# One comparison of VectorE issued ahead of the mask operations instead of behind them

**Trace summary.** One profiled execution on the slowest core, in us unless ns is written; L12 is line 12 of the kernel. 1 busy time (PEld: TensorE's weight loads), 2 busy tenths in 40 slices (PEclk: granted clock), 3 DMA queues, 4 the chain that ended last, 5 costly groups with the idle time before them and its releaser, 6 DMA issues.

```text
span 898.7 us, 33404 instructions
## 1 busy us (share of the span) xinstructions
PE 862.9 (96%) x14676; PEld 854.5 (95%) x14676; DVE 708.4 (79%) x1258; ACT 561.8 (63%) x994; POOL 311.4 (35%) x593
## 2 busy tenths in 40 slices
PE   5688999999999999999999999999999999999997
PEld 5578999999999999999999999999999999999996
DVE  6897777878787877878787877878787877878676
ACT  4575886657666676757666676757666676777101
POOL 3564334224232424224132424224132424232323
PEclk9689999999999999999999999999999999999999
DMA  7999999796988979796998979796997979770133
GB/s 139 146 202 109 109 114 101 78 105 72 104 98 82 98 79 98 78 105 74 103 99 81 97 79 100 77 106 75 101 101 78 99 78 101 75 82 8 39 77 83
DMA packets 52017, 83.76 MB, mean 93 GB/s; under 512 B 10464, under 2 KB 18720, under 8 KB 51616
## 3 DMA queue, kind: packets, MB, share of 16 engines
q0 software_dynamic: 33792, 67.11, 76.2%
q1 hardware_dynamic: 16880, 13.47, 5.3%
q10 hardware_dynamic: 1200, 1.05, 0.4%
HBM read 278.73 MB, written 4.23 MB: 315 GB/s over the span
## 4 chain that ended last, share of the span: by engine, by line
PE 87%; DVE 5%; ACT 2%; issue 1%; POOL 1%; POOLq 0%; DVEq 0%; ACTq 0%
PE psA L865 48%; PE psL L887 23%; PE psT L846 12%; PE psA L887 2%; ACT below L713 1%; DVE masks L538 1%; DVE below L529 1%; DVE masks L542 1%; DVE V L599 1%; PE psA L926 1%; POOL p L299 0%; DVE adj_ring L591 0%; PE psT L917 0%; PE psL L832 0%; DVE sums L551 0%
## 5 line engine op out<-in xcount | busy, mean ns | idle before, releaser
L713 ACT ACTIVATE below<-s_rows,t_column 128x512 int8<-128x512 f32 x768 | 485.2, 723 | 72.8 <-DVE masks L538 72.6
L865 PE MATMUL psA<-V,masks 128*128 128x130 f16 x8192 | 511.7, 221 | 12.4 <-DVE masks L542 12.4
L865 PEld LDWEIGHTS psA<-V,masks 128*128 128x128 fp8e4 x8192 | 479.7, 99 | 14.0 <-issue 10.4
L551 DVE TENSOR_TENSOR sums<-sums,psL 128x516 f32<-128x516 f32 x232 | 160.5, 692 | 133.2 <-issue 110.2
L887 PE MATMUL psL<-h,adj_ring 128*128 128x129 f16 x3712 | 248.5, 220 | 0.3 <-DVE sums L551 0.2
L887 PEld LDWEIGHTS psL<-h,adj_ring 128*128 128x128 fp8e4 x3712 | 219.6, 98 | 1.3 <-issue 0.7
L538 DVE TENSOR_TENSOR masks<-psT,below 128x1024 uint16<-128x1024 uint16 x256 | 175.6, 686 | 21.3 <-PE psT L846 14.1
L542 DVE TENSOR_TENSOR masks<-psT,masks 128x1024 uint16<-128x1024 uint16 x256 | 177.1, 692 | 8.9
L846 PE MATMUL psT<-ident,adj_ring 128*128 128x128 bf16 x2048 | 157.6, 220 | 0.0
L214 POOL DMA_DIRECT2D adj_ring<-adj x64 | 50.6, 790 | 263.7 <-PE psL L887 245.5
L529 DVE TENSOR_SCALAR below<-s_rows,neg_t_column 128x512 int8<-128x512 f32 x256 | 141.9, 555 | 0.0
(11 more groups left out here) (131 smaller groups left out, 421.3 us busy)
## 6 DMA issues: line engine op xcount, KB each, us to landing
adj_ring<-adj POOLq DMA_DIRECT2D x64, 1024.0 KB, 14.3
s_rows<-s_dram SPq DMA_DIRECT2D x2, 1536.0 KB, 18.8
xb<-x SPq DMA_DIRECT2D x16, 128.0 KB, 7.5
x_dram<-xb SPq DMA_DIRECT2D x16, 128.0 KB, 2.3
out<-adj_ring SPq DMA_DIRECT2D x8, 256.0 KB, 2.6
adj_ring<-x SPq DMA_DIRECT2D x2, 512.0 KB, 5.7
adj_ring<-x ACTq DMA_DIRECT2D x2, 512.0 KB, 6.2
s_rows<-s_dram SPq DMA_DIRECT2D x1, 768.0 KB, 8.6
```

The source lines that it names most:

```text
L551: dve.tensor_tensor(held, held, pair(v)[:, :, 0:GW], ALU.add).then_inc(added, 2)
L713: last = act.activation(G[:, u % GB, q, :, l], srow[:, rows], ACT.Sign, bias=tcol[:, tile:tile + 1])
L865: last = pe.matmul(psA[:, b, VW * k:VW * k + VW], mask[:, q, b * P:b * P + P, l], V[:, tile, VP * k:VP * k + VW], start=(c == 0 and q == 0 ...
```

**Timings so far.**

| what | value |
| --- | --- |
| time, median of 3 runs | 901.91 us (900.73 to 904.05) |
| time of the profiled execution | 900.73 us, span 898.7 us |
| TensorE busy | 862.9 us, 96% |
| VectorE busy | 708.4 us, 79% |
| ScalarE busy | 561.8 us, 63% |
| GpSimd busy | 311.4 us, 35% |
| chain that ended last | TensorE 87%, VectorE 5% |

**Computes.**

```python
h = maximum(layernorm(x), 0)
Wh = h @ W                                        # 8192 x 64
e = (Wh @ a1)[:, None] + (Wh @ a2)[None, :]
e = leaky_relu(e, 0.2)
att = softmax(where(adj > 0, e, -9e15), axis=1)
x = x + elu(att @ Wh)

h = maximum(layernorm(x), 0)
deg = adj.sum(axis=0)
agg = einsum('ji,jd->id', adj, h)
x = x + relu(agg @ U.T / deg[:, None])
```

**Patch.** VectorE's `below(u + 2)` moves within the loop's iteration from behind `masks(u + 1)` to ahead of the parts of V and of `masks(u + 1)`, directly behind `add`. No operation, size or semaphore changes.

```diff
                 if LAG < u <= HELD + LAG:
                     add(u - LAG - 1)
+                if u + 2 < NU:
+                    below(u + 2)
                 if u + 2 < NV:
                     v_part(u + 2)
                 if u + 1 < NV:
...
                 if u + 1 < NU:
                     masks(u + 1)
-                if u + 2 < NU:
-                    below(u + 2)
                 if u >= US:
                     post(u // US - 1, u % US)
```

**Estimate beforehand.** The prediction took TensorE to bound the kernel: 901.9 us + 0 in the steady part + 0 to 1 us at the start gave about 902.2 us, with a range of 899.8 to 905.2 us.

**After the run.** The edit cost 0.67% of the run time.

The changed kernel takes 908.58 us (median of 7 runs, 906.13 to 909.48) against 902.73 us for the kernel before in the same rounds (7 runs, 899.96 to 904.37). The ratio is 1.0067, with a 95% interval of 1.0052 to 1.0082: slower by 5.9 us. The profiled execution took 909.89 us, its span is 907.9 us.

The account below looks back on a forecast made before the run.

Parts of the forecast that it names:

- TensorE bounds the steady part, and masks are ready 1.34 us early: Steady unit: masks end at 406.05, the attend needing them starts at 407.39, so TensorE would not wait for them.
- TensorE waits for masks in the first units only, and from 88 us on never: Attend's waits for VectorE's masks: 12.4 us in nine waits, all placed where parts of V are still made.
- A comparison ahead of the masks costs 0.48 to 0.58 us of slack, at most 1.04 us: Steady units: the moved comparison would leave some 0.8 us of the masks' slack, or 0.3 us if stretched; 0 us lost.
- The strongest way to slower: Four units of each of 14 row tiles: comparison stretched 0.2 us past the slack, adding 11 us; slower had 12%.
- TensorE never waits for the comparison, so having it earlier gains nothing: Whole loop: no work is removed and the comparison only moves within VectorE's cycle, so the gain is nothing.
- At the start up to 1 us: V stage, before sums begin at unit 28: one earlier comparison could delay the end once, by 0 to 1 us.

**Why the prediction missed the 5.9 us.**

The prediction was no change, 902.2 us in a range of 899.8 to 905.2 us; the kernel took 908.58 us against 902.73 us before. The main cause is one meeting per row tile. The moved VectorE comparison starts during GpSimd's issue of an adj load and ends only 0.30 us after GpSimd's 128x520 add behind that issue. It takes 1.88 us instead of 0.48 us, its masks come 0.51 us late, and TensorE loses that, once in each of 13 row tiles: 13 times 0.52 us is 6.8 us in the steady stretch. A gain of 1.3 us elsewhere hides part of it. With the comparison put ahead in that unit alone the kernel took 910.95 us; with it ahead everywhere but there, 902.16 us; with it ahead everywhere and GpSimd's add held back by about 1 us, 899.50 us, beside 902.79 us for the kernel before.

- *TensorE bounds the steady part, and masks are ready 1.34 us early.* Right. That slack also gives the price: 1.88 - 1.34 = 0.54 us of lateness, against 0.51 us seen.
- *TensorE waits for masks in the first units only, and from 88 us on never.* A misreading of the trace of before. Four of its nine waits lie later, before the sums begin and after they end: 0.22 and 1.18 us at 111.49 and 119.63 us, 0.22 and 1.19 us at 808.11 and 816.25 us, 2.8 us in all.
- *A comparison ahead of the masks costs 0.48 to 0.58 us of slack, at most 1.04 us.* This is the step that failed and made the miss: at the new place it took 1.88 us. The upper bound was taken from the longest comparison in a steady stretch of the kernel before, which was long because it met a 0.73 us GpSimd operation at the old place. That operation was over at 400.40 us, the comparison 0.28 us later. The bound belongs to what GpSimd does at the new place, and there lie a 0.74 us issue and a 1.12 us add, back to back. Both rows stood in the timeline of before, beside the mask operations, which they didn't slow. They had to be read as what the comparison would meet once it stood there.
- *The strongest way to slower: the comparison meets GpSimd's operations and is stretched past the slack, 0.2 us in four units of 14 row tiles, 913 us.* This was the mechanism, and it was given at most the 12% for slower. Its size was a guess: 0.52 us in one unit of 13 row tiles came out, 6.8 us and not 11 us.
- *TensorE never waits for the comparison, so having it earlier gains nothing.* Off by 1.3 us, by way of the waits that were misread. The reciprocal and the mean of the finished rows no longer stand behind the comparison, so ScalarE, on which the masks wait there, is done earlier where sums are absent. In the unit that waits longest TensorE's wait fell from 1.18 to 0.77 us. That gave back 0.77 and 0.56 us, 1.3 us in all. The sum is then 6.8 - 1.3 = 5.5 us, beside 5.9 us measured.
- *At the start up to 1 us.* Not resolved. With the comparison moved only in the iteration in which GpSimd clears the sums, the kernel took 903.34 us, ratio 0.9977 to 1.0026, and in its trace the 7.00 us memset that clears them held another comparison, one that wasn't moved. The 2.8 us that the traces of before and after differ by ahead of unit 12 stay within the scatter.

The Trainium skill, SBUF — State Buffer, section "SBUF: two separate sides", calls the port pair that VectorE shares with GpSimd "an exclusive lock, not a bandwidth split": of a VectorE operation in a 2-port mode and a GpSimd operation, whichever starts first holds it for the whole instruction. This trace agrees that one waits and the other keeps its length: the comparison ended 0.30 us after the add did, and the add kept its 1.12 us. By the profile's start times the comparison was first, by 0.46 us, and the add still went ahead of it. That the comparison runs in such a mode is not shown by a run here. The Trainium skill, VectorE: DVE Perf Modes, section "Why PSUM operands drop a tier", says that this 2-port mode needs both SBUF read ports and that an operand in PSUM rules it out. The masks read PSUM, and their longest of 256 took 693 ns in the changed kernel, beside 7909 ns for the comparison. That PSUM is the reason is not shown: the two also differ in operation and type.

Left open: whether the wide add alone, without the load issue ahead of it, would hold the comparison. By the rows, free of the issue it would end at 502.19 + 0.48 = 502.67, 0.02 us after the add's start. Other meetings in the traces speak against it. In the changed kernel a comparison starts at 116.21 us with no GpSimd operation under way, and a GpSimd operation of 128x256 starts 0.19 us later: the comparison keeps its 0.48 us, and the GpSimd operation takes 0.77 us where it took 0.60 us in the kernel before. So it is likely the issue that keeps the comparison waiting until the add comes. With the wide add itself no run shows this.

**What to carry to other kernels.**

Before a VectorE operation is moved within a loop, look up what GpSimd does at its new place in every iteration, and not only in a typical one. The comparison here, which reads and writes SBUF alone, was held there until GpSimd's back-to-back operations were over, while the masks and VectorE's add of the sums, which have an input in PSUM, kept their time. What the hold takes beyond the consumer's slack, once per meeting, is the price. Where such an operation has to stand there, GpSimd's work can be shifted instead: holding its add back by one wait took the whole loss away. Look also for small operations that stand behind the one that is moved: here they, and not the masks, brought the gain.

**What the hardware showed beyond what was expected.**

- GpSimd's issue of a load (0.74 us) held the comparison like an arithmetic operation did: with nothing but the issue beside it, it took 0.68 us instead of 0.48 and ended 0.24 us after it.
- A waiting comparison didn't get in between two GpSimd operations 0.02 us apart: started 0.46 us ahead of the second one, it was held through both (1.88 us).
- Which of the two is held can turn on a few hundredths of a microsecond. In the kernel before, 13 comparisons of the steady part started in the short gap between two GpSimd operations, 0.04 to 0.07 us after the end of the one and 0.01 to 0.04 us ahead of the start of the next, of 0.73 us. All took 1.03 to 1.06 us. In the changed kernel 12 comparisons started 0.07 to 0.08 us ahead of a GpSimd operation of the same size: they took 0.48 us, and it was GpSimd's that took 0.99 to 1.01 us. Whether the lead or the operation just ended makes the difference is not shown.
- A meeting lasts as long as GpSimd's operation still runs: the 7.00 us memset kept one comparison for 5.05 us in the kernel before and, together with the load issue ahead of it, for 7.91 us in the changed one.
